# Attention probabilities multiplied by their reciprocals in SBUF, with a new order on all engines

## What was changed

The row sums are kept in the order of the probabilities, and the probabilities themselves are multiplied in place by their reciprocals: the first two pairs of tiles by VectorE, the last two by GpSimd. The widening copy, the two transposes of it and its copy out of PSUM are gone, and ScalarE copies the product with the values to attnT in place of VectorE's division. In layer 0 VectorE only gates the down product, and GpSimd adds it to the residual. The order of the work within a step is new on TensorE, VectorE, ScalarE and GpSimd.

```diff
@@ -129,10 +129,8 @@
         probs = sb("probs", [P, 6, H // 2 * S])
         probsT = sb("probsT", [P, 2, H // 2 * S])
         row_max = sb("row_max", [P, 2, H // 2])
-        sums = sb("sums", [P, 2, 2 * KT, 2, 2])
-        recip = sb("recip", [P, H])
-        wide = sb("wide", [P, H, HD])
-        spread = sb("spread", [P, KT, P])
+        sums = sb("sums", [P, 2, 2, H // 2])
+        recip = sb("recip", [P, 2, 2, H // 2])
         attnT = sb("attnT", [P, KT, BT])
         gated_a = sb("gated_a", [P, 2, D])
         pad_u8 = sb("pad_u8", [P, BT], U8)
@@ -317,6 +314,7 @@
                     load_gate(0, gate_a, b + 1, gate_a_loaded)
                 if st.mlp and lm == 0 and bm < NB - 1:
                     sp.wait_ge(down_gated, NT * (m + 1))
+                    sp.wait_ge(res_m_ready, NT * (m + 1))
                     load_gate(1, gate_m, bm + 1, gate_m_loaded)
                 if st.mlp:
                     sp.wait_ge(mlp_out, NT * (m + 1))
@@ -423,7 +421,7 @@
                                 mm.then_inc(scores_done, 1)
 
             def probs_transposes(n, x):
-                wait(pe, probs_ready, BS * n + x + 1)
+                wait(pe, normed, BS * n + x + 1)
                 if x < 2:
                     wait(pe, v_act, 8 * n + 6 + 2 * x)
                     wait(pe, v_dve, 8 * n + 6 + 2 * x)
@@ -432,21 +430,6 @@
                 for i in range(4):
                     mm = pe.transpose(bank_t[x % 2][:, i * P:(i + 1) * P], probs_of(n, x)[:, i * P:(i + 1) * P], ident[:, :])
                 mm.then_inc(probsT_done, 1)
-
-            def spread_recips(n, t):
-
-                wait(pe, wide_ready, NT * n + t + 1)
-                wait(pe, spread_ready, NT * n + t)
-                if t > 0:
-                    wait(pe, *proj_read(n, t))
-                elif n > 0:
-                    wait(pe, *proj_read(n - 1, NT))
-                    wait(pe, gelu_done, MC * (n - 1) + 3)
-                else:
-                    pe.wait_ge(gates_ready, 2)
-                for s in range(2):
-                    mm = pe.transpose(recipT[:, s * P:(s + 1) * P], wide[:, s * H // 2:(s + 1) * H // 2, :].rearrange("p h d -> p (h d)"), ident[:, :])
-                mm.then_inc(spread_done, 1)
 
             def pv(n, t):
 
@@ -463,6 +446,12 @@
 
             def project(n, l, t):
                 first_use(wproj_loaded[l])
+                if n == t == 0:
+                    pe.wait_ge(gates_ready, 2)
+                elif t == 0:
+                    wait(pe, *proj_read(n - 1, NT))
+                else:
+                    wait(pe, *proj_read(n, t))
                 wait(pe, attnT_ready, NT * n + t + 1)
                 for k in range(KT):
                     mm = pe.matmul(bank_o[0][:, 0:D], attnT[:, k, t * P:(t + 1) * P], wproj[l][:, k, :], start=(k == 0), stop=(k == KT - 1))
@@ -591,44 +580,41 @@
                     for s in (2 * g, 2 * g + 1):
                         what(n, s)
 
-                both(probs_transposes, 0)
                 if st.mlp:
                     up(m, lm, 4)
                     up(m, lm, 5)
+                    scores(n, l, b, 2)
+                both(probs_transposes, 0)
+                if st.mlp:
+                    up(m, lm, 6)
+                else:
+                    scores(n, l, b, 2)
                 pv(n, 0)
-                spread_recips(n, 0)
-                scores(n, l, b, 2)
-                if st.mlp:
-                    up(m, lm, 6)
+                if st.mlp:
                     up(m, lm, 7)
+                scores(n, l, b, 3)
                 project(n, l, 0)
-                scores(n, l, b, 3)
                 if st.mlp:
                     down(m, lm, 0)
+                    down(m, lm, 1, 0, 5)
                 both(probs_transposes, 1)
                 if st.mlp:
-                    down(m, lm, 1, 0, 4)
+                    down(m, lm, 1, 5, MC)
                 pv(n, 1)
-                spread_recips(n, 1)
-                if st.mlp:
-                    down(m, lm, 1, 4, MC)
+                if st.mlp:
+                    down(m, lm, 2, 0, 4)
                 project(n, l, 1)
                 both(probs_transposes, 2)
                 if st.mlp:
-                    down(m, lm, 2, 0, 4)
+                    down(m, lm, 2, 4, MC)
                 pv(n, 2)
-                spread_recips(n, 2)
-                if st.mlp:
-                    down(m, lm, 2, 4, MC)
-                project(n, l, 2)
-                for s in (6, 7):
-                    probs_transposes(n, s)
                 if st.nxt:
                     transposes_a(st.nxt[0], after_step=n)
+                both(probs_transposes, 3)
                 if st.mlp:
                     down(m, lm, 3, 0, 4)
+                project(n, l, 2)
                 pv(n, 3)
-                spread_recips(n, 3)
                 if st.mlp:
                     down(m, lm, 3, 4, MC)
                 project(n, l, 3)
@@ -761,21 +747,20 @@
             def row_sums(n, g):
                 for x in (2 * g, 2 * g + 1):
                     wait(dve, probs_ready, BS * n + x + 1)
-                    dve.tensor_reduce(sums[:, g % 2, :, x % 2, :], probs_of(n, x).rearrange("p (x e k) -> p x e k", e=2, k=S), AX.X, ALU.add).then_inc(sums_done, 1)
+                    if x < 2:
+                        wait(dve, recip_ready, NT * n)
+                    dve.tensor_reduce(sums[:, g % 2, x % 2, :], probs_of(n, x).rearrange("p (h k) -> p h k", k=S), AX.X, ALU.add).then_inc(sums_done, 1)
 
             def recips(n, g):
                 wait(dve, sums_done, 2 * (NT * n + g + 1))
-                wait(dve, wide_ready, NT * n + g)
-                dve.reciprocal(recip[:, :], sums[:, g % 2, :, :, :].rearrange("p x u e -> p (x u e)")).then_inc(recip_ready, 1)
+                wait(dve, normed, BS * n + 2 * g - 2)
+                dve.reciprocal(recip[:, g % 2, :, :], sums[:, g % 2, :, :]).then_inc(recip_ready, 1)
+
+            def normalise_probs(n, g):
                 wait(dve, recip_ready, NT * n + g + 1)
-                wait(dve, spread_done, NT * n + g)
-                dve.tensor_copy(wide[:, :, :], recip[:, :].unsqueeze(2).to_broadcast([P, H, HD])).then_inc(wide_ready, 1)
-
-            def divide(n, t):
-                wait(dve, spread_ready, NT * n + t + 1)
-                wait(dve, pv_done, NT * n + t + 1)
-                num = attn_num.rearrange("p (a q) -> p a q", a=KT)
-                dve.tensor_tensor(attnT[:, :, t * P:(t + 1) * P], num, spread[:, :, :], ALU.mult).then_inc(attnT_ready, 1)
+                for x in (2 * g, 2 * g + 1):
+                    at = probs_of(n, x).rearrange("p (h k) -> p h k", k=S)
+                    dve.tensor_tensor(at, at, recip[:, g % 2, x % 2, :].unsqueeze(2).to_broadcast([P, H // 2, S]), ALU.mult).then_inc(normed, 1)
 
             def add_projection(n, l, b, t):
                 wait(dve, proj_done, NT * n + t + 1)
@@ -794,13 +779,13 @@
                 wait(dve, down_done, NT * m + t + 1)
                 if l == 0:
                     wait(dve, gate_m_loaded, 32 * (b + 1))
+                    wait(dve, mlp_out, NT * m + max(t - 1, 0))
                     dve.tensor_tensor(gated_m[:, t % 2, :], banks[t % 2][:, 0:D], gate_m[:, t, :], ALU.mult).then_inc(down_gated, 1)
-                    wait(dve, down_gated, NT * b + t + 1)
-                    src = gated_m[:, t % 2, :]
-                else:
-                    src = banks[t % 2][:, 0:D]
+                    return
                 wait(dve, res_m_ready, NT * m + t + 1)
-                dve.tensor_tensor(x_attn[m % 2][:, t, :], src, x_attn[m % 2][:, t, :], ALU.add).then_inc(mlp_out, 1)
+                if m == NB and t == 0:
+                    wait(dve, mlp_out, NT * NB)
+                dve.tensor_tensor(x_attn[m % 2][:, t, :], banks[t % 2][:, 0:D], x_attn[m % 2][:, t, :], ALU.add).then_inc(mlp_out, 1)
 
 
             dve.wait_ge(setup_exp, 1)
@@ -896,58 +881,50 @@
                 if n == 0:
                     tables_l1_and_fold()
 
-                def meanwhile(g):
-
-                    if g == 1 and st.nxt and n > 0:
-                        for t in range(NT - 1):
-                            tile_stats_a(n + 1, t)
-                    if g == 3 and st.nxt and n > 0:
-                        normalise_a(n + 1, m if st.mlp else -1)
-                    if g == 4 and st.nxt:
-                        rest(n + 1, hi_done_a, lo_done_a)
-                    if g == 4:
-                        variances_m(n, 0)
-
-                def afterwards(g):
-                    if g == 2 and st.nxt and n > 0:
-                        tile_stats_a(n + 1, NT - 1)
-                        for part in range(2):
-                            variances_a(n + 1, part)
-                    if g == 3 and st.nxt and st.nxt[1] == 1:
-                        pad_mask(st.nxt[0], st.nxt[2])
-                    if g == 4:
-                        variances_m(n, 1)
-                        if st.mlp:
```

(224 more changed lines are left out.)

## The program it belongs to

```python
# x: 64 sequences x 64 positions x 256; 16 heads of 16; two layers, float32
# layer 0
mod = silu(condition) @ Wada + bada
sh_a, sc_a, gt_a, sh_m, sc_m, gt_m = split(mod, 6)
xm = layernorm(x, g1, be1) * (1 + sc_a) + sh_a
q, k, v = heads(xm @ Wqkv)
attn = softmax(where(causal, q @ k.T * hd ** -0.5, -inf))
x = x + gt_a * (merge(attn @ v) @ Wproj + bproj)
xm = layernorm(x, g2, be2) * (1 + sc_m) + sh_m
x = x + gt_m * (gelu(xm @ W1 + b1) @ W2 + b2)
# layer 1: the same without the gates, with a padding mask in place of the causal one
attn = softmax(where(key_padding_mask, -inf, q @ k.T / sqrt(HD)))
x = x + merge(attn @ v) @ wo.T + bo
x = x + gelu(normed @ w1.T + b1) @ w2.T + b2
```

## Baseline

| | |
|---|---|
| median of three runs | 860.12 us (857.47 to 862.53) |
| profiled execution | 859.45 us, span 857.4 us |
| granted TensorE clock, mean | 0.992 |
| PE busy | 822.5 us (96%) |
| DVE busy | 703.0 us (82%) |
| ACT busy | 500.9 us (58%) |
| POOL busy | 375.8 us (44%) |
| chain that ended last | PE 68%, DVE 17%, issue 6%, ACT 6%, POOL 1% |
| 238 to 290 us (layer 0): PE, DVE, ACT, POOL busy | 51.22, 46.06, 31.82, 25.31 us |
| 500 to 700 us (layer 1): PE, DVE, ACT, POOL busy | 198.55, 166.86, 125.74, 77.53 us |

### Its profile

One profiled execution on the slowest core, in us unless ns is written; L12 is line 12 of the kernel. 1 busy time (PEld: TensorE's weight loads), 2 busy tenths in 40 slices (PEclk: granted clock), 3 DMA queues, 4 the chain that ended last, 5 costly groups with the idle time before them and its releaser, 6 DMA issues.

```text
span 857.4 us, 20026 instructions
## 1 busy us (share of the span) xinstructions
PE 822.5 (96%) x7572; PEld 708.2 (83%) x7572; DVE 703.0 (82%) x1670; ACT 500.9 (58%) x916; POOL 375.8 (44%) x402
## 2 busy tenths in 40 slices
PE   8869999999999999999998999999999999999998
PEld 7757888888888888888787878898888879898887
DVE  7777898888989899898988877888888888888750
ACT  4525838375483846648475484756648484765833
POOL 3602816437272553817437181432616153251624
PEclk9989999999999999999999999999999999999999
DMA  9401021030302103030120301001010100100000
GB/s 316 114 1 50 2 71 67 2 99 2 99 2 49 52 2 99 2 99 2 59 70 1 103 1 36 19 2 53 2 54 2 53 2 2 53 2 26 2 26 25
DMA packets 32975, 36.87 MB, mean 43 GB/s; under 512 B 2224, under 2 KB 30640, under 8 KB 32880
## 3 DMA queue, kind: packets, MB, share of 16 engines
q1 hardware_dynamic: 32880, 35.60, 14.0%
HBM read 27.08 MB, written 8.52 MB: 42 GB/s over the span
## 4 chain that ended last, share of the span: by engine, by line
PE 68%; DVE 17%; issue 6%; ACT 6%; POOL 1%; DMA 1%; DVEq 0%; POOLq 0%; SPq 0%; ACTq 0%
PE bank_l L513 16%; PE bank_l L363 8%; PE bank_t L363 7%; PE bank_s L363 5%; PE bank_o L468 5%; PE bank_s L420 5%; PE bank_t L433 4%; PE bank_o L461 4%; PE bank_o L363 4%; DVE sums L764 3%; ACT hid_full L1000 2%; PE bank_o L448 2%; DVE row_max L756 2%; PE bank_l L493 2%; PE bank_s L349 2%
## 5 line engine op out<-in xcount | busy, mean ns | idle before, releaser
L1170 POOL TENSOR_TENSOR hid_lo<-hid_full,hid_hi 128x512 fp32r<-128x512 f32 x128 | 162.7, 1302 | 78.3 <-ACT hid_hi L1012 78.3
L513 PE MATMUL bank_l<-w_hi,hid_hi 128*128 128x256 f32 x480 | 143.4, 299 | 0.1
L513 PE MATMUL bank_l<-w_lo,hid_hi 128*128 128x256 f32 x480 | 133.7, 279 | 0.0
L513 PE MATMUL bank_l<-w_hi,hid_lo 128*128 128x256 f32 x480 | 133.7, 279 | 0.0
L985 ACT ACTIVATE probsT<-bank_t 128x512 f32<-128x512 f32 x128 | 69.8, 598 | 94.0 <-PE bank_t L433 94.0
L980 ACT ACTIVATE probs<-probs 128x512 f32<-128x512 f32 x128 | 75.5, 628 | 47.4 <-DVE probs L759 47.3
L756 DVE TENSOR_REDUCE row_max<-bank_s 128x8 f32<-128x512 f32 x128 | 87.7, 685 | 10.6 <-PE bank_s L420 9.0
L513 PEld LDWEIGHTS bank_l<-w_hi,hid_hi 128*128 128x128 f32 x480 | 90.8, 189 | 5.1 <-DVE gated_m L797 1.9
L1133 POOL TENSOR_TENSOR rstd_m<-ve_m,half_neg 128x3 f32<-128x3 f32 (+1 forms) x32 | 23.3, 728 | 160.4 <-DVE ve_m L659 160.4
L759 DVE TENSOR_TENSOR probs<-bank_s,row_max 128x512 f32<-128x512 f32 x128 | 88.5, 691 | 4.4
L513 PEld LDWEIGHTS bank_l<-w_lo,hid_hi 128*128 128x128 f32 x480 | 91.2, 190 | 0.0
(11 more groups left out here) (154 smaller groups left out, 2024.1 us busy)
## 6 DMA issues: line engine op xcount, KB each, us to landing
x_in<-in_x SPq DMA_DIRECT2D x8, 512.0 KB, 6.6
gate_a<-gate_table SPq DMA_DIRECT2D x16, 256.0 KB, 4.2
gate_m<-gate_table SPq DMA_DIRECT2D x16, 256.0 KB, 5.2
between_layers<-x_attn SPq DMA_DIRECT2D x8, 512.0 KB, 5.8
x_in<-between_layers SPq DMA_DIRECT2D x8, 512.0 KB, 5.1
out<-x_attn SPq DMA_DIRECT2D x7, 512.0 KB, 3.2
stage<-in_w SPq DMA_DIRECT2D x2, 1024.0 KB, 10.9
early<-in_wada SPq DMA_DIRECT2D x1, 1024.0 KB, 8.0
```

The lines of the kernel that those rows point to most:

```text
L513: mm = pe.matmul(bank[:, 0:D], hid[x][:, c, t * P:(t + 1) * P], w2[w][:, c, :], start=(c == x == w == 0), stop=(c == MC - 1 and x == 1))
L1170: pool.tensor_tensor(hid[1][:, c, :], hid_full[:, c % 4, :], hid[0][:, c, :].bitcast(F32), ALU.subtract).then_inc(hid_lo_done, 1)
```

## Expected

The matrix engine was taken to bound the steps where the change acts. 860 - 24 (transposes removed) + 16 (stalls) - 6 (layer 0 savings) = 846 us, with a range of 832 to 862.

## On the chip

The edit cost 2.1% of the run time.

The changed kernel took 879.4 us (median of 4 runs, 878.0 to 879.94) against 861.33 us of the kernel before beside it: a ratio of 1.0209, 95% interval 1.0163 to 1.0256. It is slower by 18 us.

What follows compares the result with a forecast made beforehand.

Steps and rivals of the forecast that it cites:

- TensorE is packed where the change acts: The matrix engine bounds these steps: busy 198.55 of 200 us from 500 to 700 us, 51.22 of 52 in layer 0.
- Two transposes per tile go, 64 x 0.37 = 23.7 us: In attention, the transposes spreading each of 64 tiles' reciprocals hold 0.37 us of the chain; removing them frees 23.7 us.
- A multiplication costs VectorE what the subtraction of the same shape costs, 0.691 us, and VectorE is 29 us lighter: VectorE loses widening copy, division and half the layer 0 addition, gains 64 multiplications (44 us): about 29 us lighter.
- GpSimd can hold its 64 multiplications and 32 additions: GpSimd, 44% busy, takes 64 multiplications at 1.302 us each, 83 us, plus the 32 additions, and can hold that.
- 0.7 us of stall at the first pair, 0.3 us at the second: In each step TensorE's transposes wait for sums, reciprocal and multiplications of a pair of tiles: about 16 us in all.
- Layer 0 saves 6 us more: In layer 0 VectorE's chain, 46.06 of 52 us busy, gets shorter, saving another 6 us, an estimate.
- The way named as the strongest to a slower kernel: GpSimd's multiplications of pairs 2 and 3 come behind remainders and residuals and slow VectorE: 876 us; chance of slower 0.13.
- Latency: Theory that the multiplications stand too late in VectorE's order, overlapped or not; moving them early should give 850 to 860 us.
- VectorE's sum of work: Load theory: VectorE has too much to do; cutting GpSimd's rests saves no more than 5 us, 874 us or more.

## Review

### Why the prediction was wrong

The forecast was 846 us, faster; measured were 879.4 us against 861.33 us before. Main cause of the slowdown: VectorE's in-place multiplication of the first pair of probability tiles runs at the same time as GpSimd's rests of the hidden tiles, and each engine's instructions then wait for the other's. The pair takes 2.95 to 3.02 us instead of 1.29 us, TensorE waits 1.02 us for its second tile in each regular step, and a step is 1.3 us longer. With GpSimd's first four rests cut to 8 columns in every MLP but the first, and nothing else changed, TensorE didn't wait there and the changed kernel took 863.05 us, 16 us less, while the same cut in the kernel before gave nothing (861.51 us).

The collision isn't the whole miss. Without it the changed kernel is level with the one before, not 14 us faster. The forecast change was -14 us and the measured one +18 us, 32 us apart: 17 us come from the price of the removed transposes, forecast at 24 us and measured at 7, and 16 us from the collision. The other terms (16 us of waits less 6 us of savings in layer 0) were forecast at 10 us together and leave about 9 us, a net that hides errors both ways. Step by step:

- "TensorE is packed where the change acts." Right in layer 1, where TensorE waits 0.17 us in a step before. In a layer 0 step it waited 0.73 us (0.48 for the product with the values, 0.25 for a normalised tile).
- "Two transposes per tile go, 64 x 0.37 = 23.7 us." This step failed, by the largest amount. In the kernel before, with the two transposes made one narrow one, 7 us were gained, 0.15 us a tile in a layer 1 step and 0.06 us in a layer 0 step. The block from the product with the values through the down products went from 2.33 to 2.20 us with the change; the down products behind took 0.24 us longer when nothing stood between.
- "A multiplication costs VectorE what the subtraction of the same shape costs, 0.691 us, and VectorE is 29 us lighter." This step failed too, and it turned a kernel of equal time into a slower one. The subtraction reads one operand from PSUM; the multiplication reads and writes SBUF alone. Alone it does cost that: its median is 690 ns with the rests cut. Next to GpSimd it costs up to 1768 ns, 1249 on the mean. VectorE became 55 us heavier, 84 us away from the forecast: 36 us of that are in the multiplications (64 x 0.558), 30 us in the normalisation of the next stage, which rose from 26.1 to 55.8 us, and the rest in other instructions with their tiles in SBUF.
- "GpSimd can hold its 64 multiplications and 32 additions." Right for GpSimd: 1064 ns each and no transposes seen waiting for them. What its work does to VectorE's was left out. The warning was in the profile before: the widening copy, 128x256 in SBUF, took 0.96 us next to the rests and 0.30 us with GpSimd idle.

```profile
598.04 2.54 POOL L1170 TENSOR_TENSOR hid_lo<-hid_full,hid_hi 128x512 fp32r<-128x512 f32 x2 [5.09 <-ACT hid_hi L1012]
599.77 0.96 DVE L772 COPY wide<-recip 128x256 f32<-128x256 f32 x1
616.62 0.30 DVE L772 COPY wide<-recip 128x256 f32<-128x256 f32 x1
```

- "0.7 us of stall at the first pair, 0.3 us at the second." The places were right, the sizes weren't, and the errors offset each other in part. At the first pair the forecast had the multiplications end 10.3 us after the step's first row maximum starts. Without the collision they end after 9.61 us and TensorE waits for nothing; with it they end after 11.35 us. At the second pair TensorE stands idle for 0.30 us in a layer 1 step, as forecast (0.44 us from the end of its stream of down products: the last starts at 627.33 us, the next could start at 627.45, and the transposes start at 627.89). In a layer 0 step it waits 1.10 and 0.48 us there; GpSimd's residuals meet this pair too, which takes 2.33 us.
- "Layer 0 saves 6 us more." Not seen in the time. With the rests cut a layer 0 step is 50.48 us, against 50.42 before. The two waits of 0.73 us a step did go; the 1.58 us at the second pair took their place. The GpSimd addition in layer 0 is neutral: with it given back to VectorE the kernel took 881.55 us and the layer 0 step 51.87 us against 51.76.
- The way named as the strongest to a slower kernel did hold that GpSimd's multiplications slow VectorE. It put the overlap at the third and fourth pair, where TensorE had work enough: the normalisations there took 3.79 us for four and the chain stayed on TensorE. Its 876 us came near the measured time by luck: the overlap that cost was with the rests, which had been there all along.

The books: 861 us, less 7 for the transposes, plus 16 for the collision at the first pair, is 870 us. The last 9 us or so no run isolates. The waits at the second pair stand there, 0.30 us in a layer 1 step and 1.58 us in a layer 0 step; how much of the latter is collision and how much lateness is open. The start of the program adds a spread of its own: the first step took 51.84 us in the profiled execution of the kernel before and 54.25 us after, but 54.77 us in the kernel before with the rests cut, whose first step is the same program.

Latency was the strongest rival. When the pair's multiplications were put ahead of two tiles' subtractions, the kernel took 878.83 us, no better. In layer 1 the pair met no rest and the step fell by 0.80 us to 49.77 and no more, since TensorE then waited for the subtractions. In layer 0 the pair met other work of GpSimd: steps in which it took 1.60 us lasted 51.27 us, and one in which it took 2.75 us lasted 52.43 us. VectorE's sum of work isn't the cause: with the rests cut VectorE is still busy 34.5 us longer than in the kernel before (737.5 against 703.0 us), and the kernel took 2.1 us longer than the 860.93 us of the kernel before beside it. Nor is the pair's own work what makes it long: with the multiplications of the first pair cut to an eighth of their width they still took 2.11 us a pair next to the rests, and the kernel took 866.8 us.

The Trainium skill, page "SBUF — State Buffer", section "Who interferes with whom", says that VectorE and GpSimd share one pair of SBUF ports under an exclusive lock, and that whoever comes second waits for the whole instruction; by its section "SBUF: two separate sides", this takes in a VectorE instruction with two SBUF inputs against a GpSimd instruction that reads SBUF. The traces agree: the narrow multiplications, an eighth of the work, took about 1.05 us each next to rests of about 1.3 us, and the reductions and subtractions from PSUM kept 0.68 and 0.69 us.

### What to carry to other kernels

Before giving VectorE an instruction that lives in SBUF alone, look at what GpSimd does in that stretch: price it by an SBUF-only neighbour that overlaps GpSimd, not by one that reads PSUM. A GpSimd that is 44% busy is not free if its instructions lie where VectorE's are on the way to the bound engine. What TensorE gets back from a removed instruction is the change in the start of what follows, which can be less than half of its slot in the chain.

### What the runs showed of the hardware that wasn't expected

- An overlapped VectorE instruction is charged for GpSimd's instruction more than for its own size: 128x64 multiplications took 2.11 us for two next to rests of 128x512, and 128x512 multiplications 1.29 us for two without them (3.02 us with them).
- A tensor-scalar instruction with its tensor in SBUF suffers as well: 128x256 normalisations went from about 0.40 us to a median of 0.94 us while GpSimd multiplied.
- After the 32 small products with the values, twelve down products take 1.61 to 1.62 us; with one transpose of 16 columns in between they take 1.38 us, and that transpose 0.21 us.
